# All second attention before the routed tiles, four shared tiles behind them, router weights sent with the rows

### What does this kernel compute?

```
x  = input
xn = layernorm(x)
x  = x + attention0(xn) * silu(experts0(xn))     # 16 heads, bias by position; top-1 of 8 experts
xn = layernorm(x)
x  = x + attention1(xn) * silu(experts1(xn))     # the part that the change touches
```

```
attention1: Q = xpos(xn Wq), K = xpos(xn Wk), V = xn Wv
            p = softmax(Q K^T) * 0.9^|n-m|;  s = p V
experts1:   logits = xn Wr / sqrt(128);  the top 2 of 8 by logits + rb
            w = softmax of the two logits
            routed = sum over the two experts e of w_e * ((xn W1_e) * silu(xn W3_e)) W2_e
            shared = ((xn Ws1) * silu(xn Ws3)) Ws2           # every token
            result = routed + shared
```

### What was edited?

- All 16 batches of attention stand in front of the routed tiles; `FIRST`, the second call of `attend`, POOL's decay and the mixing between batches are gone.
- Shared tiles 12 to 15 (`LATE = 4`) stand behind the routed tiles on PE, ACT and DVE; 6 to 11 stay in front. `pace` counts six instead of ten shared tiles.
- The two weights of a token are finished in the middle: the chosen logits and their difference while PE ranks, two Exps on ACT behind the middle's shared tile 1, the normalisation in front of the positions. The first weight is written into column 129 of `R.xn`, and POOL copies the second weight there between the two rounds, so each sent row takes its own weight along. POOL's sends also wait for the weights.
- `read_y` is now two products of 128x128 with the weight in the row as scalar, instead of one copy of 128x256.
- `mix` is two plain additions of 128x512 a group. ACT does Silu for a group as soon as it is mixed. Even batches are gated on POOL, odd ones on DVE, where the batch of the group before stands behind a group's mix.

```diff
-FIRST = 13
+LATE = 4
-OF_DVE1 = tuple(range(6, B))
-GATES = (0, 3, 1, 4, 2, 5, 6, 7)
+OF_DVE1 = tuple(range(1, B, 2))
+OF_POOL1 = tuple(range(0, B, 2))
...
@@ middle, scalar
             read_y(act, i)
+            if i == 1:
+                for n in range(2):
+                    act.wait_ge(s["diff_ok"], n + 1)
+                    act.activation(R.weight[n][:], top_logit[n], ACT.Exp).then_inc(s["exps"], 1)
...
@@ middle, vector
                           ).then_inc(s["mask_ok"], 1)
+        dve.wait_ge(s["logits_ok"], 1)
+        for n in range(2):
+            step(dve.tensor_tensor(hit[:], R.logits[:], R.pick[n][:], ALU.mult))
+            step(dve.tensor_reduce(top_logit[n], hit[:], X, ALU.add))
+        step(dve.tensor_tensor(best[:], top_logit[0], top_logit[1], ALU.max))
+        for n in range(2):
+            dve.tensor_tensor(top_logit[n], top_logit[n], best[:], ALU.subtract).then_inc(s["diff_ok"], 1)
         dve.wait_ge(s["ranked"], 1)
...
         step(dve.tensor_tensor(slot[:], slot[:], start[:].unsqueeze(2).to_broadcast([P, E, NT]), ALU.add))
+        dve.wait_ge(s["exps"], 2)
+        step(dve.tensor_tensor(best[:], R.weight[0][:], R.weight[1][:], ALU.add))
+        step(dve.reciprocal(best[:], best[:]))
+        dve.tensor_tensor(R.xn[:, :, P + 1:P + 2], R.weight[0][:].unsqueeze(2), best[:].unsqueeze(2), ALU.mult
+                          ).then_inc(s["weight_ok"], 1)
+        dve.tensor_tensor(R.weight[1][:], R.weight[1][:], best[:], ALU.mult).then_inc(s["weight_ok"], 1)
...
@@ second, gpsimd
         pool.wait_ge(ms["xn_ok"], NT)
+        pool.wait_ge(ms["weight_ok"], 1)
         pool.wait_ge(ms["placed"], 1)
...
-            pool.wait_ge(s["renamed"], half + 1)
+            if half == 0:
+                pool.wait_ge(ms["weight_ok"], 2)
+            pool.tensor_copy(R.xn[:, halves[half][0]:halves[half][-1] + 1, P + 1:P + 2],
+                             R.weight[1][:, halves[half][0]:halves[half][-1] + 1].unsqueeze(2)).then_inc(s["renamed"], 1)
+            pool.wait_ge(s["renamed"], 2 * (half + 1))
...
         for i in range(tiles):
             send_out(i)
-        for b in rest:
-            decay_it(b)
-        for b in range(OF_DVE1[0]):
-            gated(b)
+        for n, b in enumerate(OF_POOL1):
+            gated(n, b)
...
@@ second, tensor
-        attend(pe, first)
+        attend(pe, range(B))
...
-        attend(pe, rest)
+        sh_up(pe, late[0])
+        for i in late:
+            if i + 1 in late:
+                sh_up(pe, i + 1)
+            sh_down(pe, i)
...
@@ second, scalar
-        for n in range(2):
-            act.wait_ge(s["diff_ok"], n + 1)
-            act.activation(R.weight[n][:], top_logit[n], ACT.Exp).then_inc(s["exps"], 1)
-        read_scores(act, first)
+        read_scores(act, range(B))
...
-        read_scores(act, rest)
-        gate_all(act)
+        for i in late:
+            sh_gate(act, i)
+        for g in range(NG):
+            gate_group(act, g)
...
@@ second, vector: read_y
-        dve.tensor_copy(y_out[r], py[u][:, 0:2 * P].rearrange("p (k d) -> p k d", k=2)
-                        ).then_inc(s["y_ok"], 1)
+        for k in range(2):
+            out = dve.tensor_scalar(y_out[r][:, k, :], py[u][:, k * P:(k + 1) * P], x_in[r][:, k, P + 1:P + 2], None,
+                                    ALU.mult)
+        out.then_inc(s["y_ok"], 1)
...
@@ second, vector: mix, and what gates a batch on DVE
+        dve.tensor_tensor(f.shared[:, of, :], f.shared[:, of, :], top[r][:, 0, :, :], ALU.add).then_inc(s["first_ok"], 1)
+        dve.wait_ge(s["first_ok"], g + 1)
+        dve.tensor_tensor(f.shared[:, of, :], f.shared[:, of, :], top[r][:, 1, :, :], ALU.add).then_inc(s["mixed"], 1)
+
+    def gated(dve, n, b):
+        of = slice(2 * b, 2 * b + 2)
+        dve.wait_ge(s["s_ok"], 2 * (b + 1))
+        dve.wait_ge(s["gate_ok"], b // 2 + 1)
+        dve.tensor_tensor(R.s[:, of, :], R.s[:, of, :], f.shared[:, of, :], ALU.mult).then_inc(s["dve_prod"], 1)
+        dve.wait_ge(s["dve_prod"], n + 1)
+        dve.tensor_tensor(R.x[:, of, :], R.x[:, of, :], R.s[:, of, :], ALU.add).then_inc(s["dve_x"], 1)
...
@@ second, vector: the order
-            if i == own[1]:
-                weights(dve)
-        rotations(dve, first, True, {})
-        normalise(dve)
+        rotations(dve)
...
-        dve.wait_ge(s["steps"], 9)
-        rotations(dve, rest, False, {FIRST: (0, 1), FIRST + 1: (2, 3, 4), FIRST + 2: (5, 6, 7)})
...
+        sh_mult(dve, late[0])
+        for i in late:
+            if i + 1 in late:
+                sh_mult(dve, i + 1)
+            sh_read(dve, i)
+        for g in range(NG):
+            mix(dve, g)
+            if g:
+                gated(dve, g - 1, OF_DVE1[g - 1])
+        gated(dve, NG - 1, OF_DVE1[NG - 1])
```

More of the change, by code:

```diff
@@ L1393, in second @@
     top_in = [again() for r in range(TOPS)]
-    own = range(SHARED0, SHARED)
+    own, late = range(SHARED0, SHARED - LATE), range(SHARED - LATE, SHARED)
     n_own = len(own)
-    first, rest = range(0, FIRST), range(FIRST, B)
     def load_w(sp, i):
@@ L1508, in sh_up @@
         wait_if(pe, s["sh_hid"], n - 1)
+        if i == late[0]:
+            pe.wait_ge(s["hid_ok"], tiles)
         for c in range(4):
@@ L1518, in sh_down @@
         wait_if(pe, s["sh_y"], n - 1)
+        if i == late[0]:
+            pe.wait_ge(s["y_ok"], tiles)
         pe.wait_ge(s["sh_hid"], n + 1)
@@ L1661, in sh_gate @@
         wait_if(act, s["sh_hid"], n - 1)
+        if i == late[0]:
+            act.wait_ge(s["hid_ok"], tiles)
         act.activation(pre[u].rearrange("p c s -> p (c s)"), ph[u][1][:], ACT.Silu).then_inc(s["sh_pre"], 1)
@@ L1701, in out, with gate_group @@
                            scale=rden[b % 2][:, k:k + 1]).then_inc(s["s_ok"], 1)
-    def gate_all(act):
-        act.wait_ge(s["mixed"], NT)
-        for g in GATES:
-            of = slice(GT * g, GT * (g + 1))
-            act.activation(f.shared[:, of, :], f.shared[:, of, :], ACT.Silu).then_inc(s["gate_ok"], 1)
+    def gate_group(act, g):
+        of = slice(GT * g, GT * (g + 1))
+        act.wait_ge(s["mixed"], g + 1)
+        act.activation(f.shared[:, of, :], f.shared[:, of, :], ACT.Silu).then_inc(s["gate_ok"], 1)
     def read_scores(act, batches):
@@ L1744, in sh_mult @@
         wait_if(dve, s["sh_down"], n - 1)
+        if i == late[0]:
+            dve.wait_ge(s["down_ok"], tiles)
         dve.tensor_tensor(hid[u].rearrange("p c s -> p (c s)"), ph[u][0][:],
@@ L1797, in mix @@
     def mix(dve, g):
[L1798 removed]
+        r, of = g % TOPS, slice(GT * g, GT * (g + 1))
         dve.wait_ge(top_in[r], 32 * (g // TOPS + 1))
[L1800 to L1808 removed]
@@ L1825, in rotations @@
                 row_max(dve, b + 1)
-            for g in mixes.get(b, ()):
-                mix(dve, g)
-    def weights(dve):
-        done = [0]
-        def step(ins):
-            done[0] += 1
-            ins.then_inc(s["steps"], 1)
-            dve.wait_ge(s["steps"], done[0])
-        dve.wait_ge(ms["logits_ok"], 1)
-        for n in range(2):
-            step(dve.tensor_tensor(hit[:], R.logits[:], R.pick[n][:], ALU.mult))
-            step(dve.tensor_reduce(top_logit[n], hit[:], X, ALU.add))
-        step(dve.tensor_tensor(best[:], top_logit[0], top_logit[1], ALU.max))
-        for n in range(2):
-            dve.tensor_tensor(top_logit[n], top_logit[n], best[:], ALU.subtract).then_inc(s["diff_ok"], 1)
@@ L1845, in normalise @@
-    def normalise(dve):
-        dve.wait_ge(s["exps"], 2)
-        dve.tensor_tensor(best[:], R.weight[0][:], R.weight[1][:], ALU.add).then_inc(s["steps"], 1)
-        dve.wait_ge(s["steps"], 6)
-        dve.reciprocal(best[:], best[:]).then_inc(s["steps"], 1)
-        dve.wait_ge(s["steps"], 7)
-        for n in range(2):
-            dve.tensor_tensor(R.weight[n][:], R.weight[n][:], best[:], ALU.mult).then_inc(s["steps"], 1)
     def vector(dve):
```

73 lines of the change are left out of this document (21 added, 52 removed).

### What did one profiled run look like?

One profiled execution on the slowest core, in us unless ns is written; L12 is line 12 of the kernel. 1 busy time (PEld: TensorE's weight loads), 2 busy tenths in 40 slices (PEclk: granted clock), 3 DMA queues, 4 the chain that ended last, 5 costly groups with the idle time before them and its releaser, 6 DMA issues.

```text
span 717.8 us, 15341 instructions
## 1 busy us (share of the span) xinstructions
PE 619.3 (86%) x4794; PEld 519.3 (72%) x4794; DVE 452.1 (63%) x1824; ACT 378.8 (53%) x905; POOL 460.5 (64%) x526
## 2 busy tenths in 40 slices
PE   4798899999999999899997189998995999999720
PEld 3486577777777777589997178787994999999620
DVE  6627998888888898454443555647771333333796
ACT  6524588887878887644443373323554333333331
POOL 8524377879888889545556563575774566666444
PEclk9557899999999999999999558999998999999955
DMA  8515355544555457247775300421112577772434
GB/s 258 154 66 162 114 183 154 157 140 163 153 157 168 143 165 239 77 141 237 231 235 168 108 15 0 165 92 38 59 54 87 172 238 233 245 238 95 140 118 117
DMA packets 68736, 105.43 MB, mean 147 GB/s; under 512 B 9584, under 2 KB 45936, under 8 KB 68656
## 3 DMA queue, kind: packets, MB, share of 16 engines
q1 hardware_dynamic: 58016, 77.84, 36.2%
q0 software_dynamic: 7616, 17.32, 6.9%
q10 hardware_dynamic: 3024, 9.29, 3.3%
HBM read 69.43 MB, written 34.98 MB: 145 GB/s over the span
## 4 chain that ended last, share of the span: by engine, by line
PE 64%; DVE 13%; POOL 9%; DMA 5%; issue 5%; ACT 3%; SPq 0%; DVEq 0%; ACTq 0%; POOLq 0%
PE a_p_s L1546 7%; PE a_p_s L707 4%; PE a_p_s L617 3%; PE a_p_o L645 3%; PE a_p_s L1571 3%; PE a_p_t L722 3%; POOL slots L1449 3%; PE a_p_t L630 3%; PE a_p_o L722 3%; PE a_p_misc L1558 3%; DMA a_stacks<-parts 2%; PE a_p_t L631 2%; PE a_p_t L632 2%; PE a_p_t L1546 2%; PE a_p_qk L1558 2%
## 5 line engine op out<-in xcount | busy, mean ns | idle before, releaser
L1456 POOL DMA_INDIRECT tok<-a_e_ws,a_stacks x70 | 67.0, 957 | 44.0 <-DVE a_e_ws L1767 33.1
L1240 POOL TENSOR_TENSOR a_high<-a_high,a_top 128x768 f32<-128x768 f32 x42 | 61.6, 1468 | 37.2 <-DVE a_top L959 36.9
L959 DVE CUSTOM_DVE_ANT_0 a_high<-a_p_s,f_shared 128x256 f32<-128x256 f32 x168 | 70.1, 417 | 24.1 <-PE a_p_s L618 22.1
L1449 POOL DMA_INDIRECT slots<-k_xn,k_pos x64 | 63.7, 996 | 30.1 <-issue 15.4
L862 ACT ACTIVATE a_prob_more<-a_p_t 128x384 f32<-128x384 f32 x128 | 63.0, 495 | 37.7 <-PE a_p_t L632 35.9
L1760 DVE TENSOR_TENSOR a_e_ws<-a_p_s,a_e_ws 128x512 f32<-128x512 f32 x39 | 27.0, 692 | 80.8 <-ACT a_e_ws L1673 80.8
L617 PE MATMUL a_p_s<-a_stacks 72*128 72x256 bf16 x256 | 73.4, 288 | 3.4 <-DMA a_stacks<-parts 2.0
L1282 POOL DMA_INDIRECT tok<-a_fill,a_e_ids x46 | 44.3, 963 | 42.8 <-DVE a_fill L1168 35.3
L1546 PE MATMUL a_p_s<-a_fill,a_stacks 128*128 128x256 f32 x236 | 59.1, 388 | 0.0
L618 PE MATMUL a_p_s<-a_stacks 72*128 72x128 bf16 x256 | 57.9, 226 | 0.0
L630 PE MATMUL a_p_t<-k_ident,a_low 128*128 128x128 f32 x168 | 49.2, 293 | 0.4 <-ACT f_w_sh L862 0.3
(11 more groups left out here) (293 smaller groups left out, 1900.1 us busy)
## 6 DMA issues: line engine op xcount, KB each, us to landing
a_stacks<-parts SPq DMA_DIRECT2D x64, 288.0 KB
a_stacks<-in_W SPq DMA_DIRECT2D x39, 384.0 KB, 3.5
a_e_ws<-in_W SPq DMA_DIRECT2D x23, 514.0 KB, 3.4
slots<-a_fill ACTq DMA_DIRECT2D x21, 432.0 KB, 2.8
parts<-a_part SPq DMA_DIRECT2D x32, 192.0 KB, 2.5
a_stacks<-slots SPq DMA_DIRECT2D x35, 144.0 KB, 3.2
a_fill<-slots SPq DMA_DIRECT2D x27, 144.0 KB, 2.4
k_x<-in_x SPq DMA_DIRECT2D x8, 256.0 KB, 4.3
```

Of the source, the lines that this page charges most:

```text
L959: dve.tensor_tensor_reduce(out=out[:, x, :], in0=p_s[n % banks][:, cols], in1=bias_q[:, h, at], scale=1.0, scalar=3.0e38, op0=ALU.add, op1 ...
L1240: pool.tensor_tensor(arg[:, 0:subtracted, :], arg[:, 0:subtracted, :], top[r][:, t, 0:subtracted].unsqueeze(2).to_broadcast([P, subtracted ...
L1449: pool.indirect_dma_start(D["slots1"], bass.IndirectOffsetOnAxis(ap=R.pos[n][:, t:t + 1], axis=0), R.xn[:, t, :], None).then_inc(done, 16)
L1456: pool.indirect_dma_start(D["tok1"], bass.IndirectOffsetOnAxis(ap=x_in[r][:, k, P:P + 1].bitcast(I32), axis=0), y_out[r][:, k, :], None).t ...
```

### How long did it take before?

| | |
|---|---|
| median of 3 runs | 713.06 us (711.78 to 713.98) |
| the profiled execution: its own time | 719.64 us |
| the profiled execution: span from first to last instruction | 717.8 us |
| mean granted PE clock in it | 0.907 |
| PE busy | 619.3 us, 86% |
| PE weight loads busy (beside PE) | 519.3 us, 72% |
| POOL busy | 460.5 us, 64% |
| DVE busy | 452.1 us, 63% |
| ACT busy | 378.8 us, 53% |

### What did the forecast say?

PE was taken to bound most stages, leaving gains at the attention-routed joint and the end. First mix at 679.9 plus 25.7 ends at 705.6 instead of 712.0; 6.4 us off the 713.06 median gives 706.7, range 700 to 711.

### Faster or slower?

The edit saved 0.84% of the run time.

The changed kernel takes 708.66 us (median of 18 runs, 706.01 to 712.05) where the kernel before, run beside it, takes 715.66 us (18 runs). The ratio is 0.9916, 95% interval 0.9893 to 0.9938: faster by 0.6 to 1.1%. This ratio is an estimate of its own from all these runs and not the quotient of the two medians, which is 0.9902. The prediction was 706.7 after 713.06, which is a ratio of 0.9911. So the forecast was 6.4 us less and the medians lie 7.0 us apart.

A forecast was written before the change was run, and what follows sets the result against it.

The forecast's parts named there:

- send behind the first score: In attention: POOL's send after the first score starts at 481.3 instead of 490.45, then sends run without a wait.
- first turn: Joint of attention and routed tiles: PE turns the first tile at 553.3, 1.4 us later, set by POOL's last send.
- a group: End: one group's mix plus a gate batch each on DVE and POOL takes 3.10 us, bounds 2.23 and 4.0.
- The step that failed: Program end: the 5.8 us behind the last addition, last store and closing, stay as before.
- The end stretch: First mix to last addition: 1.43 plus seven groups at 3.10 plus 2.5, together 25.7 us.
- The middle: Before attention: two table loads and two Exps on ACT make the middle end 1.3 us later, bounds 0 and 1.65.
- Sharing between DVE and POOL: End gating: a batch costs DVE 0.80 us alone; a batch on POOL costs DVE 0.93 us.
- Rival (a): End: DVE's plain additions starve POOL, whose batches lag; time 710 us; chance 0.15.
- Rival (b): End: POOL's gating fits into DVE's gaps, so the end is cheap; time 700 us; chance 0.12.
- Rival (d): Routed stage: products replacing the copy slow POOL's sends; above 0.16 us each POOL sets the pace; chance 0.05.
- (c): Front: slower sends, costlier weight copies or a middle losing more add 2 to 4 us, 708.7 to 710.7; chance 0.10.
- (e): Whole kernel: no change, because POOL's 1.4 us and the middle grow to 6 us; chance 0.04.

The follow-up runs named there:

- the one with the memset: The change with all 16 gate batches on DVE, plus one unused 128x8 POOL memset behind the last; ratio 0.9911 to the kernel before.
- the one with POOL's early batches: The change with POOL gating only batches 0, 2, 4 and 6, DVE all others; ratio 0.9819 to the kernel before.
- the plain mixing alone: Kernel before, its order kept, with weights finished in the middle and sent in the rows, and plain 128x512 additions; ratio 0.9942.
- the order alone: The change's order and gate split, but with the kernel before's weights and 64 scaled additions of 128x128; ratio 0.9991 to the kernel before.
- the faster pace: The change with all gates on DVE, each batch of four POOL sends waiting for one score less; ratio 0.9776 to the kernel before.
- the mix moved as well: The change with all gates on DVE, sends paced one score earlier, first mix ahead of the last shared tile's read; ratio 0.9791 to the kernel before.
- One line in the kernel before: The kernel before with its six POOL gate batches given to DVE; ratio 0.9925 to the kernel before.
- earliest mix: The change with all gates on DVE, first mix between reads of shared tiles 13 and 14, last read behind the second mix; ratio 0.9821 to the kernel before.

### Why was the prediction right, and where two errors cancelled?

The total was right: 6.4 us less in the forecast, a ratio of 0.9911, and 0.9916 measured. The account held up to the last addition. In part the total is luck, since terms of opposite sign cancelled. Step by step, with 7.68 added to after:

| step | predicted | after |
|---|---|---|
| sends start | 455.4 | 455.82 |
| attention starts | 474.8 | 473.35 |
| send behind the first score | 481.3 | 479.82 |
| last send starts | 548.8 | 548.71 |
| attention ends | 551.7 | 551.86 |
| first turn | 553.3 | 553.22 |
| first down-projection | 560.5 | 559.88 |
| PE free | 667.9 | 667.31 |
| first mix | 679.9 | 679.20 |
| a group | 3.10 | 3.06 |
| last addition ends | 705.6 | 703.76 |
| from there to the span's end | 5.8 | 8.62 |

**The step that failed** is "so 5.8 us follow the last addition: the last store and the closing of the program, which stay". They don't stay: the runs show that they don't hang on the last addition. In six profiles in which POOL works to the end (before, the change twice, both halves, the one with the memset) the span ends 9.27 to 9.36 us behind POOL's last instruction. In the others it ends 2.2 to 2.6 us behind DVE's last addition. The 5.8 us of before were 9.3 us from POOL, seen from an engine that ended 3.5 us later. In the change POOL's last batch ends 0.7 us ahead of DVE's, so the same 9.3 us show as 8.6. The memset run shows this with one added instruction, and the one with POOL's early batches shows that POOL may work as long as it ends early. What happens in these 9.3 us isn't in the profile; that remains open.

How much of it reaches the times: the three runs in the change's order with POOL at the end have ratios of 0.9916, 0.9926 and 0.9911, mean 0.9918; the six without it 0.9869, 0.9829, 0.9819, 0.9821, 0.9776 and 0.9791, mean 0.9818. That is 0.0100, or 7.1 us, but it holds the other edits of the six too. Their profiles take 302.9 and 295.2 us from the mark on average, 7.7 us apart. The pair that differs by the memset alone gives 7.1 us in the profiles and 4.4 us in the times, and with intervals of 0.4% to either side of each run the times leave some 1 to 8 us open. That there is a gain is shown; its size in the times is known roughly.

**Terms that were mis-sized, and cancelled.** The end stretch was given 25.7 us and took 24.56. From the last group's mix to the end it took 696.08 - 691.20 = 4.88 where the sum had 3.10 + 2.5, which is 0.7 of it; the rest lies in the shorter groups. That is 1.1 of the 1.8 us by which the last addition came earlier; 0.6 came from the clock behind the joint, where the first up-projection took 3.17 us instead of 3.62. The closing took back 2.8, which leaves the aligned span 1.0 us above the forecast. Two more pairs cancelled in the front. The middle was to lose 1.3 us; its first shared products did come 1.1 us later (47.67 instead of 46.54 us behind the mark), but ran with the full clock, 2.75 us instead of 4.04 before, so attention started 1.45 us earlier than forecast. This isn't chance from one execution to the next: the same products take 2.75 or 2.76 us in all ten profiles whose middle holds the weights' arithmetic, and 3.97 to 4.04 us in the three whose middle is that of before. Why the clock stayed up there I can't tell from the traces. Attention then took 78.5 instead of 76.9 us, in part because its last products ran at the lower clock (2.07 where the earlier trace rows has 1.16), and the sends behind the first score came every 1.35 us instead of 1.32; the forecast had added its eight further sends at 1.26.

**The middle.** The Trainium skill, page "ScalarE: Activation LUTs", section "What ACT_TABLE_LOAD costs", adds a drain of 1.38 us to each load. The trace doesn't agree: 437.12 + 1.28 is 438.40 and Exp starts at 438.41, and behind the second load Silu starts 0.01 us after it too. The sum by the rows was the right one.

**Sharing between DVE and POOL** was priced right, 0.93 us of DVE's time for a batch on POOL, predicted and measured. But the conclusion wasn't drawn. The prediction had both prices in one paragraph, 0.80 for a batch on DVE and 0.93 for the loss while POOL does one, which says that POOL's help costs 0.13 us a group; measured 0.14. Rival (a), POOL starved by plain additions, fell: its products of 128x256 took 0.72 to 1.24 us at the end, POOL was through ahead of DVE, and with the plain mixing alone the very product of 6.28 us took 1.31. Rival (b), POOL in the gaps, fell by the same 0.93. The Trainium skill, page "SBUF — State Buffer", section "Who interferes with whom", says that a DVE operation with two SBUF inputs contends with a POOL operation that reads SBUF, over ports that only one of them holds at a time. The trace agrees: the same product takes 0.42 us on DVE alone and 0.94 beside POOL.

**Rival (d)** fell as well: the products in place of the copy cost the sends 61.69/64 = 0.964 us against 68.14/72 = 0.946, 0.02 us where 0.16 would have begun to matter. (c), a later front, fell too: the two copies took 0.22 and 0.23 us, and they and the slower sends were paid by the 1.3 us that the first shared products took less. (e), no change, fell with the ratio.

**The split.** Of the 5.4 us in the profile the plain mixing alone gives 4.3 and the order alone 1.0. That is read at the span's end; at DVE's last addition, from the mark, it looks different: 302.9 us before, 298.5 with the mixing alone, 298.6 with the order alone, 294.7 with both. So the order alone won as much as the mixing alone up to there, 4.3 and 4.4 us, and lost 3.3 of it again because it lets POOL work to the end (9.06 us behind the last addition instead of 5.81). Its 4.3 us have two parts. The end stretch, from the first mix, took 31.59 us instead of 33.98, though a group with the old mixing keeps DVE for 3.99 us. The first mix came 1.9 us earlier, and here the clock helped: the first up-projection took 1.89 us instead of 3.62, and the first down-projection started 147.69 us behind the mark instead of 149.97. No other profile had that, so 2.3 us of the order's gain may be this execution's luck.

**The best version** is the change with all gates on DVE and the faster pace: 701.38 us, ratio 0.9776. Its neighbours, without the pace or with the mix moved as well, can't be told from it within the intervals. Of its 2.2%, about 0.8 are the change's. By the profiles most of the rest is POOL's early end: 303.3 us from the mark with the change, 295.0 here.

### What carries over to other kernels?

Look at what each engine's last instruction is, and not only at the last store: here the cheapest gain was to let POOL end early. One line in the kernel before gave a ratio of 0.9925, and the whole change 0.9916. When two engines take turns, compare what the helper costs the helped with what the work costs there directly; 0.93 against 0.80 stood in the rows before anything was built. When a change is split into halves, read both at the same inner point as well as at the end: here the closing hid most of what the order gave. And a wait removed at a place where PE stands idle can be taken back by the clock: read the duration of the first products behind it, not just their start.

### What did the runs show of the hardware?

- The span ends 9.27 to 9.36 us behind POOL's last instruction in every one of the six profiles in which POOL works to the end, even if this is a memset of 0.10 us; 2.2 to 2.6 us behind DVE's last addition in the seven others, where POOL ends at least 12 us ahead of that addition.
- The clock fell at the joint in every profile of the change and its variants, but it came back at different points: the first up-projection took 3.17 and 3.21 us in the two profiles of the change, 2.97 to 3.07 in those with all or half of the gates moved to DVE, 3.62 in the two with the faster pace and with the plain mixing alone, as before, and 1.89, all of it at full clock, with the order alone. There the fall came earlier, in attention's last products but one (2.01 us). But in the second profile of all gates on DVE these took 2.03 us, and the first up-projection 3.02, so an early fall doesn't settle it.
- The first shared products behind the middle, 12 of them, took 2.75 or 2.76 us in the ten profiles with the weights' arithmetic in the middle and 3.97 to 4.04 us in the three without.
- The fetch for a group's mix, two transfers of 256 KB, took 4.6 us from the first issue to use (earliest mix), just behind the sends it waits for.
- Beside DVE's scaled additions of 128x128 one product of POOL took 2.28 us (128x256, with the order alone) and one 6.28 us (128x512, before), which took 1.31 beside plain additions; plain additions of 128x512 themselves took up to 1.75 us where attention's POOL work ran beside them (with the mixing alone).
